# Products of constants that nothing reads, put into TensorE's waits of a vision tower's first attention

## The chip, the cores and the metric

The kernel runs on one core of one Trainium2 chip. The time is device microseconds from the start to the end of one execution, taken as the median of several; lower is better. A profiled execution of the same program gives the rows of the trace.

## The reference

The program is a small vision tower for 128 images of 96 x 96. A wavelet tokenizer makes 64 tokens of width 64 for each image, a class token is put ahead (65 tokens), and four residual layers follow, each on the layer-normed tokens: an attention by phases, a mixture of experts, a linear recurrence, and a transformer block with another mixture of experts. The change lies in the first attention, of which the position half and the combination matter here:

```python
def _pos_stream(x, base_phases, Wvp, bvp):
    ...
    value = x @ Wvp + bvp
    mem_real = jnp.cumsum(value * cos_p, axis=1)
    mem_imag = jnp.cumsum(value * sin_p, axis=1)
    retrieved = mem_real * cos_p + mem_imag * sin_p
    ...
gates = softmax(relu(x @ Wg1 + bg1) @ Wg2 + bg2)
combined = gates[:, :, 0:1] * pos_retrieved + gates[:, :, 1:2] * content_retrieved
normed = layernorm(combined) * ln_g + ln_b
return x + normed @ Wo + bo
```

## The kernel before

Each stage is a block of five instruction streams, one for each engine, in the order in which the code writes them; between blocks all engines meet at a barrier. Streams wait on each other by semaphores. Nothing reorders the work: what stands ahead in an engine's stream runs ahead.

All products are in float32. `early` is a tile of constants and weights that the tokenizer stage has loaded; its column ranges `ident` (a 128 x 128 identity) and `tokW` (128 x 512 weights of the tokenizer) are used by the change.

The first projection (`project0`) walks 13 tiles of 5 tokens x 128 images. VectorE centres and normalises a tile, ScalarE squares and GpSimd takes a power for the deviation, TensorE turns it round (`transposes`, psT), ScalarE copies it to `nT` (`keep_norm`), TensorE multiplies it by the first layer's weights (`first_layer`, psA) and the gates' (psG), ScalarE takes the tanh, TensorE multiplies once more (psB). On TensorE the stream begins with the transposes of tile 0, which wait for VectorE's first normalised tile.

The content stage (`content0`) walks 16 groups of 8 images and leaves the content half of the attention in `phi`.

The combining stage (`combine0`) walks the tokens in order: tile 0 is the class token, tiles 1 to 8 have 8 tokens each, so N is 9. For each tile:
- `position_values`: psP, the position values, as two products of 128 x 512 (one of 128 x 128 for tile 0)
- `sums` on VectorE: the running sums over tokens, eight chained instructions, one for each token, on psP
- `positions`: psQ, eight products of the running sums; it waits for the sums of its own tile
- `contents`: psC, the content half, sixteen products of 64 x 64
- ScalarE puts the gates on psC and psQ, VectorE mixes and normalises (`mixing`, `variance`, `normalise`, with a power on GpSimd)
- `turn`: psN, transposes of the normalised tile, and `projection`: psW, the output weights; VectorE adds psW to the tokens (`residual`). projection(g) waits for the residual of tile g-1, as psW has one buffer.

TensorE's loop sets the order around the change:

```python
for g in range(N + 2):
    if g + 1 < N:
        contents(g + 1)
    if 2 <= g:
        turn(g - 2)
    if g + 1 < N:
        positions(g + 1)
    if g + 2 < N:
        position_values(g + 2)
    if 2 <= g:
        projection(g - 2)
```

The same stage normalises the first tile of the next layer at its end (`centre_next` and its like). Then the first mixture of experts begins.

Of the kernel before, what the change touches and what calls it, by code (L numbers as in the profile page):

```python
# [41 lines left out]
class Room:  # L42
# [9 lines left out]
    def ps(self, name, rows, cols):  # L52

        banks = -(-cols // 512)
        return self.ctx.enter_context(self.nc.psum_tensor(f"{self.phase}_{name}", [rows, banks * 512], F32))
# [62 lines left out]
def over_width(per_token):  # L118

    return per_token.unsqueeze(2).to_broadcast([B, T, D])  # L120


def rstd_step(pool, stats, minus_half, rstd_asked, rstd_ready, n):
# [175 lines left out]
def project0(nc, early, c, h, n_all, minus_half, nT, phi, gate_diff):  # L299

    NG = 16
    with ExitStack() as ctx:
        room = Room(nc, ctx, "project0")
        sb, ps = room.sb, room.ps
# [5 lines left out]
        psT, psA, psB, psG = ps("psT", D, TOK), ps("psA", 128, TOK), ps("psB", 128, 1024), ps("psG", B, T * NG)  # L310
# [10 lines left out]
        with nc.Block() as block:  # L321
# [106 lines left out]
            @block.tensor  # L428
            def _(pe):
                def transposes(g):  # L430
                    pe.wait_ge(n_set, g + 1)
                    need(pe, nT_set, g)
                    for t in range(T):
                        last = pe.transpose(psT[:, t * B:(t + 1) * B], n_all[:, g * T + t, :], early[:, c["ident"]])
                    last.then_inc(T_mm, 1)

                def first_layer(g):
                    pe.wait_ge(nT_set, g + 1)
                    need(pe, tanh1_set, g)
                    for begin, n in pieces():  # L440
                        last = pe.matmul(psA[:, begin:begin + n], early[:, c["wkq1"]],
                                         nT[:, g * TOK + begin:g * TOK + begin + n], start=True, stop=True)
                    last.then_inc(A_mm, 1)

                def gates_layer(g):
                    need(pe, gate_p_set, g)
                    for t in range(T):
                        col = g * TOK + t * B
                        last = pe.matmul(psG[:, t, :], nT[:, col:col + B], early[:, c["wg1"]], start=True, stop=True)
                    last.then_inc(G_mm, 1)  # L450

                def second_layer(g):
                    pe.wait_ge(tanh1_set, g + 1)
                    need(pe, tanh2_set, g)
                    hidden = tanh1[g % 2][:, :].rearrange("p (t b) -> p t b", b=B)
                    for half in range(2):
                        for x in range(2):
                            rows = slice(D * x, D * x + D)
                            last = pe.matmul(psB[D * half:D * half + D, x, :], early[rows, c["wkq2"]][:, rows],
                                             hidden[rows, :, HALF_B * half:HALF_B * half + HALF_B], start=True, stop=True)  # L460
                    last.then_inc(B_mm, 1)

                transposes(0)
                for g in range(NT):
                    first_layer(g)
                    if g < NT - 1:
                        transposes(g + 1)
                    gates_layer(g)
                    if g >= 1:
                        second_layer(g - 1)  # L470
                second_layer(NT - 1)
# [173 lines left out]
def combine0(nc, early, c, h, nT, phi, gates, cs, cs_diag, late_in, first):  # L645
# [3 lines left out]
    N = len(TILES)  # L649
    with ExitStack() as ctx:  # L650
        room = Room(nc, ctx, "combine0")
        sb, ps = room.sb, room.ps
# [8 lines left out]
        psP = ps("psP", 128, W * B)  # L661
        psC, psQ, psW = ([ps(f"{name}{k}", B, W * D) for k in range(n)] for name, n in (("psC", 1), ("psQ", 2), ("psW", 1)))
        psN = ps("psN", 128, W // 2 * B)
        psC, psQ, psW = ([x[:, :].rearrange("b (t d) -> b t d", d=D) for x in y] for y in (psC, psQ, psW))
        (step, half_set, P_mm, z_set, Q_mm, C_mm, con_set, pos_set, mix_set, cen_set, sq_set, rstd_asked, rstd, normed_set,
         N_mm, NT_set, W_mm, added, next_centred, next_squared, next_asked, next_rstd, next_set, next_hi, next_lo) = room.sems(
# [2 lines left out]
        ident = early[:, c["ident"]]  # L669
# [4 lines left out]
        with nc.Block() as block:  # L674
# [155 lines left out]
            def _(pe):  # L830
# [27 lines left out]
                def turn(g):  # L858
                    n = TILES[g][1]
                    pe.wait_ge(normed_set, g + 1)  # L860
                    need(pe, NT_set, g)
                    if n == 1:
                        last = pe.transpose(psN[0:D, 0:B], normed[g % 2][:, 0, :], ident)
                    else:
                        for k in range(n // 2):
                            last = pe.transpose(psN[:, k * B:(k + 1) * B],
                                                normed[g % 2][:, 2 * k:2 * k + 2, :].rearrange("b t d -> b (t d)"), ident)
                    last.then_inc(N_mm, 1)
# [18 lines left out]
                for g in range(N + 2):  # L887
                    if g + 1 < N:
                        contents(g + 1)
                    if 2 <= g:  # L890
                        turn(g - 2)
                    if g + 1 < N:
                        positions(g + 1)
                    if g + 2 < N:
                        position_values(g + 2)
                    if 2 <= g:
                        projection(g - 2)


# [1522 lines left out]
```

## Time and profile before

| | us |
|---|---|
| median of 3 runs | 1137.13 (1136.37 to 1138.28) |
| the profiled execution's own time | 1146.28 |
| its span, first to last instruction | 1144.5 |
| TensorE's products busy, share of the span | 1049.8 (92%) |
| VectorE busy | 867.1 (76%) |
| ScalarE busy | 599.3 (52%) |
| GpSimd busy | 446.2 (39%) |
| mean granted TensorE clock, of full speed | 0.957 |

Busy times are sums of the engine's instructions. The granted clock is recorded as a share of 2.4 GHz; in the stretches of this trace it is 1.00 or 0.50, and a mean between them is a stretch that holds both. In the names of the trace PE is TensorE, DVE VectorE, ACT ScalarE and POOL GpSimd. One float32 product shows as two matmul records.

### The profile page before, as it was taken

The page shows a single profiled execution, that of the slowest core. Times are in us where ns is not written, and L with a number is a line of the kernel's source. Part 1 is how long each engine was busy: PE and PEld are TensorE (multiplying, and loading weights), DVE is VectorE, ACT ScalarE, POOL GpSimd, SP SyncE. Part 2 cuts the span into 40 slices and gives each one's busy share as a digit, 9 for nine tenths or more (in the row PEclk, how much of TensorE's full clock was granted, in tenths as well). Part 3 has the DMA queues.
Part 4 walks back from the last instruction along what each step waited for, and adds up shares of the span by engine and source line. Part 5 has one row for each costly group of instructions (what it writes and reads, how often), then busy time and mean ns, then how long its engine had stood idle before and what let it go on. Part 6 is the DMA issues. An engine that isn't in the chain of part 4 may idle for free. (4 is left out here: it accounts for less than half of the span.)

```text
span 1144.5 us, 24225 instructions
## 1 busy us (share of the span) xinstructions
PE 1049.8 (92%) x8559; PEld 770.7 (67%) x8559; DVE 867.1 (76%) x2076; ACT 599.3 (52%) x1295; POOL 446.2 (39%) x597
## 2 busy tenths in 40 slices
PE   7697888789999999999789989987999999999996
PEld 2376756567777777776665557765777777777775
DVE  2786948867777777778879689966788887877876
ACT  2375735555556555666334457764554545545542
POOL 3224302303444344434347377723133343333332
PEclk9897978889999999999899989998999999999999
DMA  8200000000000000000000000000000000000000
GB/s 239 111 1 2 2 1 1 1 1 2 1 2 1 2 1 1 1 1 1 1 1 1 1 2 3 3 2 1 2 6 7 7 7 13 7 6 7 7 7 12
DMA packets 3456, 13.59 MB, mean 12 GB/s; under 512 B 400, under 2 KB 2192, under 8 KB 2960
## 3 DMA queue, kind: packets, MB, share of 16 engines
q1 hardware_dynamic: 3056, 8.00, 2.4%
q0 software_dynamic: 288, 4.11, 0.9%
q8 instruction: 69, 1.13, 0.4%
q14 instruction: 43, 0.35, 0.1%
HBM read 9.98 MB, written 2.13 MB: 11 GB/s over the span
## 5 line engine op out<-in xcount | busy, mean ns | idle before, releaser
L1489 PE MATMUL moe_psU<-moe_nT_parts,moe_w_hi 128*128 128x320 f32 x988 | 325.0, 339 | 4.0 <-DVE moe_hid L1392 2.3
L1489 PE MATMUL moe_psU<-moe_nT_parts,moe_w_lo 128*128 128x320 f32 x988 | 297.1, 311 | 0.0
L1489 PEld LDWEIGHTS moe_psU<-moe_nT_parts,moe_w_hi 128*128 128x128 f32 x988 | 188.1, 190 | 59.6 <-issue 50.1
L1489 PEld LDWEIGHTS moe_psU<-moe_nT_parts,moe_w_lo 128*128 128x128 f32 x988 | 188.8, 191 | 0.0
L1386 DVE TENSOR_TENSOR moe_hid<-moe_psU,moe_silu 128x320 f32<-128x320 f32 x286 | 139.3, 491 | 56.5 <-ACT moe_silu L1160 49.0
L1070 POOL TENSOR_TENSOR moe_sum<-moe_scaled 128x256 f32<-128x256 f32 x124 | 94.9, 765 | 163.6 <-DVE moe_scaled L1376 163.4
L1160 ACT ACTIVATE moe_silu<-moe_psU 128x320 f32<-128x320 f32 x286 | 125.2, 438 | 56.8 <-PE moe_psU L1489 44.6
L1165 ACT ACTIVATE moe_hid<-moe_psU,middle 128x320 f32<-128x320 f32 x260 | 129.3, 526 | 31.1 <-PE moe_psU L1489 28.9
L1392 DVE TENSOR_SCALAR moe_hid<-moe_psU,middle 128x320 f32<-128x320 f32 x156 | 85.5, 549 | 55.5 <-PE moe_psU L1489 54.6
L1500 PE MATMUL moe_psY<-moe_hid,late 128*64 128x320 f32 x832 | 123.5, 439 | 0.9 <-DVE moe_hid L1386 0.9
L1500 PE MATMUL moe_psY<-moe_hid,middle 128*64 128x320 f32 x832 | 123.5, 439 | 0.7 <-ACT moe_hid L1165 0.7
L126 POOL TENSOR_TENSOR moe_stats<-moe_stats,minus_half 128x5 f32<-128x5 f32 x26 | 30.5, 1172 | 223.7 <-DVE moe_stats L1267 223.7
L1151 ACT COPY moe_y<-moe_psY 128x640 f32<-128x640 f32 x52 | 36.0, 693 | 107.5 <-PE moe_psY L1500 107.5
L1376 DVE TENSOR_TENSOR moe_scaled<-moe_psM,moe_weights 128x512 f32<-128x512 f32 x123 | 84.0, 683 | 10.4 <-PE moe_psM L1513 8.8
L1500 PEld LDWEIGHTS moe_psY<-moe_hid,middle 128*64 128x64 f32 x832 | 55.3, 136 | 49.8 <-issue 9.8
L1500 PEld LDWEIGHTS moe_psY<-moe_hid,late 128*64 128x64 f32 x832 | 55.3, 136 | 49.6 <-issue 10.6
L2006 POOL COPY attention_keys_b<-attention_keys 32x520 f32<-32x520 f32 x60 | 74.8, 1247 | 33.5 <-PE heads_psS L2030 18.3
L1149 ACT ACTIVATE moe_y<-moe_psY,middle 128x640 f32<-128x640 f32 x52 | 41.3, 795 | 88.2 <-PE moe_psY L1500 88.2
L1513 PE MATMUL moe_psM<-early,moe_y 128*128 128x128 f32 x492 | 73.8, 273 | 0.8 <-ACT moe_y L1151 0.8
L1072 POOL TENSOR_TENSOR moe_sum<-moe_sum 128x128 f32<-128x128 f32 x124 | 57.4, 463 | 22.1 <-POOL moe_sum L1070 22.1
L1513 PEld LDWEIGHTS moe_psM<-early,moe_y 128*128 128x128 f32 x492 | 59.9, 140 | 3.5 <-ACT moe_y L1151 1.3
L2128 ACT COPY heads_probT<-heads_psP 65x512 f32<-65x512 f32 x64 | 34.2, 584 | 29.1 <-PE heads_psP L2039 29.1
(342 smaller groups left out, 1908.1 us busy)
## 6 DMA issues: line engine op xcount, KB each, us to landing
images<-in_x SPq DMA_DIRECT2D x8, 576.0 KB, 10.9
late<-in_late POOLq DMA_DIRECT2D x1, 2456.5 KB, 11.8
out_tokens<-h SPq DMA_DIRECT2D x13, 160.0 KB, 1.8
middle<-in_middle POOLq DMA_DIRECT2D x1, 1554.0 KB, 6.7
early<-in_early SPq DMA_DIRECT2D x1, 1043.0 KB, 18.9
early<-in_early SPq DMA_DIRECT2D x1, 80.0 KB, 2.0
```

What stands on the lines that cost most here:

```text
L1070: chain.link(pool.tensor_tensor(sum4[:, t, :], scaled[:, t, 0:4 * D], scaled[:, t, 4 * D:8 * D], ALU.add))
L1072: chain.link(pool.tensor_tensor(sum2[:, t, :], sum4[:, t, 0:2 * D], sum4[:, t, 2 * D:4 * D], ALU.add))
L1149: ins = act.activation(dst, psY, ACT.Identity, bias=late[:, c["b2"]][:, p:p + 1])
L1160: act.activation(sil[bank][:, :], psU[u % 2][:, 0:HALF], ACT.Silu).then_inc(hid_act, 1)
L1165: act.activation(hid[hid_of[u]][:, :], psU[u % 4][:, 0:HALF], ACT.Relu, bias=late[:, c["b1"]][:, k:k + 1]).then_inc(hid_act, 1)
L1376: dve.tensor_tensor(scaled[:, t, :].rearrange("b (e d) -> b e d", e=E), turned_bank(t, ending).rearrange("b (e d) -> b e d", e=E), weights ...
L1386: dve.tensor_tensor(hid[hid_of[u]][:, :], psU[2 + gate_bank[u]][:, 0:HALF], sil[gate_bank[u]][:, :], ALU.mult).then_inc(hid_dve, 1)
L1392: dve.tensor_scalar(hid[hid_of[u]][:, :], psU[u % 4][:, 0:HALF], late[:, c["b1"]][:, k:k + 1], 0.0, ALU.add, ALU.max).then_inc(hid_dve, 1)
L1489: last = pe.matmul(psum[:, 0:HALF], w[:, col:col + SPLIT], moving, start=(part == 0), stop=(part == 1))
L1500: last = pe.matmul(psY[64 * side:64 * side + 64, half, :], w[:, block_at, :], hid[hid_of[u]][:, :], start=start, stop=stop)
L1513: last = pe.transpose(turned_bank(t, ending)[:, p * 128:(p + 1) * 128], y[slot][:, p, t * B:(t + 1) * B], ident)
L2006: ins = pool.tensor_copy(kb[i % 2][rows, :, hd, :].rearrange("p b t -> p t b"), by_token(kx)[rows, :, i * BG:(i + 1) * BG])
```

## The change

A helper multiplies two ranges of constants into a PSUM bank, n times, with no wait and no signal. It is called at three places of TensorE's stream: at the beginning of the first projection (3 products, into psA ahead of its first use), ahead of `positions(g + 1)` of the combining stage for g of 0 to 3 (2, 2, 2 and 1 products, into a new bank psX), and ahead of `projection(g - 2)` for g of N-2 and N-1 (1 and 2 products). No instruction reads what they write.

```diff
--- before.py
+++ after.py
@@ -118,6 +118,12 @@
 def over_width(per_token):
 
     return per_token.unsqueeze(2).to_broadcast([B, T, D])
+
+
+def products_unread(pe, psum, early, c, n):
+
+    for _ in range(n):
+        pe.matmul(psum[:, 0:512], early[:, c["ident"]], early[:, c["tokW"]], start=True, stop=True)
 
 
 def rstd_step(pool, stats, minus_half, rstd_asked, rstd_ready, n):
@@ -460,6 +466,7 @@
                                              hidden[rows, :, HALF_B * half:HALF_B * half + HALF_B], start=True, stop=True)
                     last.then_inc(B_mm, 1)
 
+                products_unread(pe, psA, early, c, 3)
                 transposes(0)
                 for g in range(NT):
                     first_layer(g)
@@ -661,6 +668,8 @@
         psP = ps("psP", 128, W * B)
         psC, psQ, psW = ([ps(f"{name}{k}", B, W * D) for k in range(n)] for name, n in (("psC", 1), ("psQ", 2), ("psW", 1)))
         psN = ps("psN", 128, W // 2 * B)
+        psX = ps("psX", 128, 512)
+        UNREAD, UNREAD_END = {0: 2, 1: 2, 2: 2, 3: 1}, {N - 2: 1, N - 1: 2}
         psC, psQ, psW = ([x[:, :].rearrange("b (t d) -> b t d", d=D) for x in y] for y in (psC, psQ, psW))
         (step, half_set, P_mm, z_set, Q_mm, C_mm, con_set, pos_set, mix_set, cen_set, sq_set, rstd_asked, rstd, normed_set,
          N_mm, NT_set, W_mm, added, next_centred, next_squared, next_asked, next_rstd, next_set, next_hi, next_lo) = room.sems(
@@ -889,11 +898,13 @@
                         contents(g + 1)
                     if 2 <= g:
                         turn(g - 2)
+                    products_unread(pe, psX, early, c, UNREAD.get(g, 0))
                     if g + 1 < N:
                         positions(g + 1)
                     if g + 2 < N:
                         position_values(g + 2)
                     if 2 <= g:
+                        products_unread(pe, psX, early, c, UNREAD_END.get(g, 0))
                         projection(g - 2)
```

On TensorE at the beginning of the first projection, ahead of the transposes psT, there stand before:

```order
L188 UNCONDITIONAL_BRANCH
L428 UNCONDITIONAL_BRANCH
L434 MATMUL project_psT<-early,n_all 64x128 x5
L441 MATMUL project_psA<-attention_nT,early 128x512
L441 MATMUL project_psA<-attention_nT,early 128x128
```

and with the change:

```order
L194 UNCONDITIONAL_BRANCH
L434 UNCONDITIONAL_BRANCH
L126 MATMUL project_psA<-early 128x512 x3
L440 MATMUL project_psT<-early,n_all 64x128 x5
L447 MATMUL project_psA<-attention_nT,early 128x512
L447 MATMUL project_psA<-attention_nT,early 128x128
```

The three products come between the block's entry and the first transposes, which wait for VectorE; the rest of the stream keeps its order, under other line numbers.

On TensorE in the combining stage, from the contents of tile 1 to the positions psQ of tile 3, there stand before:

```order
L846 MATMUL combine_psC<-early,attention_phi 64x64 x16
L855 MATMUL combine_psQ<-attention_cs_diag,combine_running 128x64 x8
L836 MATMUL combine_psP<-attention_nT,early 128x512 x2
L846 MATMUL combine_psC<-early,attention_phi 64x64 x16
L855 MATMUL combine_psQ<-attention_cs_diag,combine_running 128x64 x8
L836 MATMUL combine_psP<-attention_nT,early 128x512 x2
L846 MATMUL combine_psC<-early,attention_phi 64x64 x16
L863 MATMUL combine_psN<-early,combine_normed 64x128
L855 MATMUL combine_psQ<-attention_cs_diag,combine_running 128x64 x8
```

and with the change:

```order
L855 MATMUL combine_psC<-early,attention_phi 64x64 x16
L126 MATMUL combine_psX<-early 128x512 x2
L864 MATMUL combine_psQ<-attention_cs_diag,combine_running 128x64 x8
L845 MATMUL combine_psP<-attention_nT,early 128x512 x2
L855 MATMUL combine_psC<-early,attention_phi 64x64 x16
L126 MATMUL combine_psX<-early 128x512 x2
L864 MATMUL combine_psQ<-attention_cs_diag,combine_running 128x64 x8
L845 MATMUL combine_psP<-attention_nT,early 128x512 x2
L855 MATMUL combine_psC<-early,attention_phi 64x64 x16
L872 MATMUL combine_psN<-early,combine_normed 64x128
L126 MATMUL combine_psX<-early 128x512 x2
L864 MATMUL combine_psQ<-attention_cs_diag,combine_running 128x64 x8
```

Each pair of products on psX lies between the last work that is ready and psQ, which waits for VectorE's running sums.

On TensorE at the last tiles, from the transposes of tile 5, through the positions of tile 8, to the transposes of tile 7, there stand before:

```order
L866 MATMUL combine_psN<-early,combine_normed 128x128 x4
L855 MATMUL combine_psQ<-attention_cs_diag,combine_running 128x64 x8
L879 MATMUL combine_psW<-early,combine_normedT 128x128 x4
L866 MATMUL combine_psN<-early,combine_normed 128x128 x4
L879 MATMUL combine_psW<-early,combine_normedT 128x128 x4
L866 MATMUL combine_psN<-early,combine_normed 128x128 x4
```

and with the change:

```order
L875 MATMUL combine_psN<-early,combine_normed 128x128 x4
L864 MATMUL combine_psQ<-attention_cs_diag,combine_running 128x64 x8
L126 MATMUL combine_psX<-early 128x512
L888 MATMUL combine_psW<-early,combine_normedT 128x128 x4
L875 MATMUL combine_psN<-early,combine_normed 128x128 x4
L126 MATMUL combine_psX<-early 128x512 x2
L888 MATMUL combine_psW<-early,combine_normedT 128x128 x4
L875 MATMUL combine_psN<-early,combine_normed 128x128 x4
```

The single product comes ahead of projection 5 and the pair ahead of projection 6, both of which wait for VectorE's residual.

## Rows read from the trace of the kernel before

**Rows 1.** Page of the kernel before: span, and the granted clock in 40 slices.
```profile
span 1144.5 us, 24225 instructions
...
PEclk9897978889999999999899989998999999999999
```

**Rows 2.** Windows: us, PE, PEld, DVE, ACT, POOL busy (count), granted clock, DMA share, GB/s.
```profile
93.00:106.70 13.70, 9.13 (x100) 7.91 (x93) 8.65 (x22) 7.66 (x13) 6.96 (x9) 0.50 0.00 0
...
154.50:157.90 3.40, 1.62 (x29) 1.49 (x27) 2.94 (x11) 1.75 (x8) 0.00 (x0) 1.00 0.00 0
157.90:164.70 6.80, 6.80 (x41) 4.26 (x42) 1.34 (x5) 2.00 (x9) 0.00 (x0) 0.50 0.01 2
...
168.10:171.50 3.40, 3.40 (x7) 1.31 (x6) 1.11 (x4) 2.26 (x9) 0.00 (x0) 0.50 0.00 0
...
174.90:181.80 6.90, 6.82 (x20) 4.59 (x20) 3.64 (x8) 2.37 (x10) 2.02 (x1) 0.51 0.00 1
...
232.90:243.20 10.30, 8.09 (x30) 7.29 (x30) 6.51 (x16) 6.04 (x12) 0.62 (x4) 0.50 0.00 0
```

**Rows 3.** Timeline, TensorE, first tiles: start, length, engine, line, operation, [idle before, releaser].
```profile
149.93 3.73 PE L836 MATMUL combine_psP<-attention_nT,early 128*128 128x512 f32 x4
153.59 1.53 PE L846 MATMUL combine_psC<-early,attention_phi 64*64 64x64 f32 x32
156.90 2.81 PE L855 MATMUL combine_psQ<-attention_cs_diag,combine_running 128*128 128x64 f32 x16 [1.78 <-DVE combine_running L700]
...
166.37 2.12 PE L855 MATMUL combine_psQ<-attention_cs_diag,combine_running 128*128 128x64 f32 x16 [1.39 <-DVE combine_running L700]
...
174.99 3.68 PE L855 MATMUL combine_psQ<-attention_cs_diag,combine_running 128*128 128x64 f32 x16 [1.84 <-DVE combine_running L700]
...
185.19 2.00 PE L855 MATMUL combine_psQ<-attention_cs_diag,combine_running 128*128 128x64 f32 x16 [1.12 <-DVE combine_running L700]
187.02 1.94 PE L836 MATMUL combine_psP<-attention_nT,early 128*128 128x512 f32 x4
...
192.18 2.00 PE L855 MATMUL combine_psQ<-attention_cs_diag,combine_running 128*128 128x64 f32 x16 [0.67 <-DVE combine_running L700]
```

**Rows 4.** Timeline, TensorE and GpSimd, last tiles of the combining stage.
```profile
218.53 1.33 PE L879 MATMUL combine_psW<-early,combine_normedT 128*128 128x128 f32 x8 [1.98 <-DVE h L736]
...
223.31 2.05 PE L879 MATMUL combine_psW<-early,combine_normedT 128*128 128x128 f32 x8 [2.59 <-DVE h L736]
...
224.65 1.64 POOL L681 TENSOR_TENSOR combine_stats<-combine_stats,combine_halves 128x8 f32<-128x8 f32 x1 [3.15 <-DVE combine_stats L724]
...
227.08 1.16 PE L879 MATMUL combine_psW<-early,combine_normedT 128*128 128x128 f32 x8 [0.87 <-ACT combine_normedT L803]
...
228.08 0.60 PE L866 MATMUL combine_psN<-early,combine_normed 128*128 128x128 f32 x4
```

**Rows 5.** Waits, 148 to 232: in total, how many, the longest.
```profile
DVE combine_running L700 <- PE combine_psP L836: 15.6, 4, 5.4
```

**Rows 6.** Windows, first projection's beginning.
```profile
42.60:48.70 6.10, 5.30 (x19) 3.53 (x19) 3.30 (x9) 2.42 (x5) 3.30 (x3) 0.50 0.00 0
```

**Rows 7.** Timeline, first projection's beginning, VectorE, ScalarE and TensorE.
```profile
37.35 0.49 DVE L335 TENSOR_REDUCE project_stats<-h 128x5 f32<-128x320 f32 x1 [2.35 <-PEq L188]
...
42.62 1.27 PE L434 MATMUL project_psT<-early,n_all 128*64 128x128 f32 x5 [8.35 <-DVE n_all L347]
...
44.67 2.50 PE L441 MATMUL project_psA<-attention_nT,early 128*128 128x512 f32 x4 [0.77 <-ACT attention_nT L399]
...
45.32 0.47 ACT L395 ACTIVATE project_sq<-project_cen 128x320 f32<-128x320 f32 x1 [0.70 <-DVE project_cen L337]
...
47.21 0.70 ACT L404 ACTIVATE project_tanh<-project_psA 128x640 f32<-128x640 f32 x1 [1.42 <-PE project_psA L441]
...
49.37 1.33 PE L441 MATMUL project_psA<-attention_nT,early 128*128 128x512 f32 x4
...
50.53 0.71 PE L434 MATMUL project_psT<-early,n_all 128*64 128x128 f32 x5
```

## The prediction

> **What bounds the kernel now.** I read the page first: a span of 1144.5 us, and in the row of 40 slices a granted TensorE clock below full speed in a few early slices, with TensorE's busy digits dipping there too [rows 1]. The chain that ended last covers the expert stages near the end only, so it says nothing of the first 250 us; what a us is worth there is read stage by stage, since the stages follow one another behind barriers. Then I cut the stretch around the edits where the granted clock changes [rows 2]. In the combining stage it is 0.50 (1.2 of 2.4 GHz) from 157.9 to 164.7, from 168.1 to 171.5 and from 174.9 to 181.8, and TensorE works nearly throughout these. Each begins within psQ or at its start, and each psQ was preceded by an idle wait of 1.78, 1.39 and 1.84 us on VectorE's running sums; the clock comes back in or behind the long psP products [rows 2, 3]. It is low once more among the last tiles, where projection 6 takes 2.05 us and projection 7 takes 1.16 [rows 4].
>
> Who pays? The list of waits: VectorE's running sums waited 15.6 us for psP, in four waits [rows 5]. So a tile is one loop: psQ, psP (two 128x512 products), eight chained sums on VectorE, the next psQ. Its length, from psQ to psQ, is 9.47, 8.62 and 10.20 us for the first three full tiles and 6.99 us for the next, which runs at full clock (starts 156.90, 166.37, 174.99, 185.19, 192.18) [rows 3]. psP alone is 3.73 us at half clock and 1.94 at full.
>
> In the first projection TensorE also works at 0.50, from 42.6 to 48.7 [rows 6], after an idle time that its first transposes end at 42.62; from 49.37 on the psA products take 1.33 instead of 2.50 us [rows 7].
>
> **The products themselves.** Thirteen 128x512 products, whose nearest row is psP of the same shape: 0.97 us each at full clock, 1.87 at half [rows 3]. They have no waits and post nothing; only TensorE's own queue stands behind them. Their reads, weights and bank touch no other engine's data.
>
> **Projection, three products.** The stage opens at about 37.3 (VectorE's first instruction, 37.35), and the transposes wait for the first normalised tile until 42.62: 5.27 us [rows 7]. Three products take 2.9 us at full clock and 5.6 at half, so they cost between nothing and 0.33 us; I take nothing, as the clock at 37.4 is still full. What they give: if the clock is full at 42.62, transposes take 0.71 instead of 1.27 us, ScalarE's copy (psA's wait of 0.77) follows, and psA runs from 42.62 + 0.71 + 0.77 = 44.10 to about 45.45. Then something else is late: ScalarE's square at 45.32 takes 0.47 us, tanh (0.70) and the second copy (about as long) come behind it, ending near 47.2, and psA of tile 1 starts there, not at 49.37 [rows 7]. That is 2.1 us. From there TensorE is the bound of the stage with no idle time in its rows, so the 2.1 us are kept to the barrier. Bounds: 0 (the clock is down again at 42.62) and 2.1; I take 2.1.
>
> **First tiles, seven products.** Two stand ahead of psQ of tiles 1, 2 and 3, one ahead of tile 4. The clock is back at 154.5, before the first two are reached at 155.1 (psC's 1.53 us from 153.59), so these take at most 1.94 us in a wait of 1.78 [rows 2, 3]: 0.16 us over at worst. The idle time that preceded the fall at 157.9 is now filled. At full clock a tile's loop is 6.99 us, of which psQ, psP and psC use about 5, leaving 2.0 us for 1.94 us of products; the third has one small transpose more, the fourth the 1.12 us wait for one product of 0.97 [rows 3]. Sum: 9.47 + 8.62 + 10.20 - 3 x 6.99 = 7.3 us. What is late next is VectorE: from tile 4 on its own work fills the loop, which is why I count nothing behind it. Bounds: 0 and 7.3; I take 7.3, because the row of 6.99 is the same loop with the clock up.
>
> **Last tiles, three products.** One stands ahead of projection 5, whose wait is 1.98 us (0.97 or 1.87: hidden), two ahead of projection 6, whose wait is 2.59 us (1.94 hidden, 3.73 not) [rows 4]. With the clock up, projection 6 takes 1.16 instead of 2.05 us and the transposes behind it 0.60, where half clock by the same ratio makes 1.06 [rows 4]. Not all of these 1.35 us arrive: the last tile's normalisation waits for GpSimd's power, done at 224.65 + 1.64 = 226.29 whatever the clock, so the last transposes can start near 227.05, not at 228.08 [rows 4]. I take 1.0, bounds 0 and 1.35.
>
> **Sum.** 2.1 + 7.3 + 1.0 = 10.4 us. The profiled execution took 1146.28 us, 9.15 above the median of the three runs (1137.13); the sum makes it 1135.9, and the same us off the median give **1126.7**.
>
> **What the shift does elsewhere.** Later stages keep half-clock stretches that no product fills: the content stage's opening (93.0 to 106.7) and the expert stage's (232.9 to 243.2) [rows 2]. Everything now arrives some us earlier, and the clock may fall or rise at another point of the work. TensorE is busy for 9.13 and 8.09 us in those two stretches; at full clock throughout the work would need about half, but part of it waits for others. I bound each at plus or minus 2.5 us and take 0.
>
> **Rivals.**
> 1. *The projection's clock falls again* between the last product and the transposes, or before psA. Then its 2.1 us are not had: 1128.8. For it: with products at full clock, 37.35 + 2.9 = 40.25, some 2.4 us of idle time remain ahead of the transposes, more than in the three waits above. Against: it is less than half of today's 5.27 us, and dense products stand ahead of it.
> 2. *The tiles were held elsewhere.* VectorE or ScalarE takes the place of psP, or the clock still falls at one of the waits, and half or less of the 7.3 us comes: 1130.4 to 1134. Against: the four waits of 15.6 us on psP.
> 3. *Slower: the clock does not follow these waits.* If it stays low where the products run, they overrun: 3.73 - 1.78, 3.73 - 1.39, 3.73 - 1.84, 1.87 - 1.12, 3.73 - 2.59 and 0.33 make 1.95 + 2.34 + 1.89 + 0.75 + 1.14 + 0.33 = 8.4 us on the loop psQ-psP-sums: 1145.5. It decides at the first pair: 0.97 or 1.87 us each. Against: the clock is full at 154.5 before that pair, and it rose in work of just this shape. The Trainium skill (TensorE: Matmul & The Clock Gate, "Why this matters for your kernels") warns only of long idle gaps between bursts of matmuls; gaps as short as these three would by that rule leave the clock up, so that filling them could lift nothing and the third rival would be what is left. The trace disagrees with the rule: it fell after waits of 1.78, 1.39 and 1.84 us [rows 2, 3].
> 4. *Given back.* The 10.4 us come, but a later opening runs longer at half clock by the 2.5 us and more above, with rival 1 beside it: 1129 to 1132.
>
> **Numbers.** A measurement of this kernel can tell about 0.2% (2.3 us) from no change. Forecast 0.62, rival 1 0.14, rival 2 0.10, rival 4 0.07, no change for a reason not seen 0.04, rival 3 0.03. The range takes the forecast less about 4 us (both openings gain, in part) to the forecast plus 4.8 (rival 1 and one opening losing): 1122.5 to 1131.5; it leaves out most of rival 2, rival 3 and no change, under 0.2. Faster by over 0.2% is everything down to 1134.8: 0.92; within it 0.05; slower 0.03.
>
> **What would show it.** Right: the clock at 1.00 from about the first pair of products to the tail of the stage; the new products near 0.9 us each; psQ to psQ at about 7 us from tile 1 on; VectorE's wait on psP gone after the first; the projection's psA of tile 1 some 2 us nearer to its stage's start. Wrong: products of 1.8 us, psQ released by the products and not by the sums, or psP still at 3.7 us with the pairs in place.

## The result and the profile after

The changed kernel takes 1132.8 us on the median of 20 executions (1129.73 to 1138.35); the kernel before takes 1137.58 on 20 executions taken with them (1133.77 to 1146.93). The ratio is 0.9954, with a 95% interval of 0.9934 to 0.9973: faster by 0.46%, or 5.2 us (the two medians differ by 4.8). Ratios with intervals, here and below, leave out the few executions over 1.5% above the fastest of their kernel, and can differ a little from the quotient of the medians. The forecast was 1126.7 in a range of 1122.5 to 1131.5: the right sign, and half the size. The result lies above the range.

The profiled execution of the changed kernel is 9.7 us shorter than that of the kernel before (1134.8 against 1144.5 [rows 1]), nearly the 10.4 of the sum. The profile's pair and the medians tell different things, and that is what the experiments are about.

The granted clock by stretch in the changed kernel's profile (columns as in [rows 2]):

```profile
37.30:42.30 5.00, 2.81 (x6) 1.06 (x6) 4.68 (x16) 1.18 (x4) 1.33 (x3) 1.00 0.00 0
42.30:52.50 10.20, 9.11 (x30) 6.22 (x31) 5.63 (x17) 3.44 (x6) 3.59 (x3) 0.52 0.00 0
...
149.70:223.60 73.90, 62.89 (x543) 43.14 (x543) 60.12 (x144) 39.81 (x150) 17.51 (x11) 1.00 0.00 1
223.60:233.90 10.30, 8.25 (x31) 7.45 (x32) 6.90 (x17) 6.04 (x12) 1.01 (x4) 0.50 0.00 0
```

From the combining stage's entry (149.7) to its end no fall is left, where [rows 2] had three among the first tiles. But in the first projection the clock is at half speed from 42.7 to 52.9 (0.4 us later than the row is cut), and TensorE is busy for 9.11 of the row's 10.2 us. In the kernel before it was so from 38.4 to 48.7, and the first 4.2 us of that lay in idle time, with no TensorE product:

```profile
38.40:42.60 4.20, 0.00 (x0) 0.00 (x0) 3.96 (x14) 1.27 (x3) 1.54 (x2) 0.50 0.00 0
```

The first tiles on TensorE, in the same profile (start, length, line, operation, idle time before):

```profile
153.84 1.98 PE L126 MATMUL combine_psX<-early 128*128 128x512 f32 x4
156.06 2.00 PE L864 MATMUL combine_psQ<-attention_cs_diag,combine_running 128*128 128x64 f32 x16 [0.24 <-DVE combine_running L709]
157.90 1.94 PE L845 MATMUL combine_psP<-attention_nT,early 128*128 128x512 f32 x4
...
160.84 1.98 PE L126 MATMUL combine_psX<-early 128*128 128x512 f32 x4
162.98 2.00 PE L864 MATMUL combine_psQ<-attention_cs_diag,combine_running 128*128 128x64 f32 x16 [0.16 <-DVE combine_running L709]
...
169.90 2.00 PE L864 MATMUL combine_psQ<-attention_cs_diag,combine_running 128*128 128x64 f32 x16
...
176.83 2.00 PE L864 MATMUL combine_psQ<-attention_cs_diag,combine_running 128*128 128x64 f32 x16 [0.27 <-DVE combine_running L709]
```

The pairs on psX take 0.94 to 0.99 us for each product, and TensorE still idles for 0.24, 0.16 and no us between them and psQ. From psQ to psQ it is 6.92, 6.92 and 6.93 us, where [rows 3] had 9.47, 8.62 and 10.20. VectorE waits less for psP (in total, how many waits, the longest):

```profile
DVE combine_running L709 <- PE combine_psP L845: 6.1, 3, 2.8
```

It was 15.6 us in four waits [rows 5]. The last tiles:

```profile
206.18 2.00 PE L864 MATMUL combine_psQ<-attention_cs_diag,combine_running 128*128 128x64 f32 x16 [0.68 <-DVE combine_running L709]
...
211.56 1.88 PE L126 MATMUL combine_psX<-early 128*128 128x512 f32 x4
214.95 1.13 PE L888 MATMUL combine_psW<-early,combine_normedT 128*128 128x128 f32 x8 [1.51 <-DVE h L745]
...
224.12 1.33 PE L1469 MATMUL moe_psM<-early,first_tile 128*128 128x128 f32 x5 [2.73 <-DVEq L1440]
```

Projection 6 takes 1.13 instead of 2.05 us [rows 4]; from psQ of tile 8 to the expert stage's first product it is 17.94 us, 1.3 less than before. The projection's beginning:

```profile
37.34 2.81 PE L126 MATMUL project_psA<-early 128*128 128x512 f32 x6 [3.29 <-PEq L194]
42.61 1.25 PE L440 MATMUL project_psT<-early,n_all 128*64 128x128 f32 x5 [2.46 <-DVE n_all L353]
44.64 2.50 PE L447 MATMUL project_psA<-attention_nT,early 128*128 128x512 f32 x4 [0.78 <-ACT attention_nT L405]
...
50.00 2.48 PE L447 MATMUL project_psA<-attention_nT,early 128*128 128x512 f32 x4
```

Here the forecast failed. The three products run at full clock and end at 40.15; TensorE then idles for 2.46 us; the transposes take 1.25 us and psA 2.50, as before. psA of tile 1 starts at 50.00, not at 47.2, and not even at the 49.37 of [rows 7].

So in this pair of executions the tiles gave 7.5 us (28.29 against 20.77 from psQ of tile 1 to psQ of tile 4) and the tail 1.3; the projection lost 1.9; and the stage's entry, where no product was added, gave 2.3 more (psP of tile 0 to psQ of tile 1 took 6.34 instead of 8.66 us), as the clock had not fallen there this time.

### The profile page after: what moved, and what is told of

Read it like the earlier page. It is cut to its first block and busy times, and to the rows that moved or that the text cites. A ratio compares the mean times of both kernels' runs of the same rounds, so it can differ in the third digit from the quotient of the medians.

```text
span 1134.8 us, 24277 instructions
## 1 busy us (share of the span) xinstructions
PE 1050.7 (93%) x8585; PEld 768.8 (68%) x8585; DVE 868.4 (77%) x2076; ACT 599.6 (53%) x1295; POOL 446.4 (39%) x597
## 3 DMA queue, kind: packets, MB, share of 16 engines
q8 instruction: 69, 1.13, 0.4%
## 5 line engine op out<-in xcount | busy, mean ns | idle before, releaser
L1387 DVE TENSOR_TENSOR moe_scaled<-moe_psM,moe_weights 128x512 f32<-128x512 f32 x123 | 83.9, 683 | 10.4 <-PE moe_psM L1524 8.8
L1524 PEld LDWEIGHTS moe_psM<-early,moe_y 128*128 128x128 f32 x492 | 59.9, 139 | 3.4 <-ACT moe_y L1162 1.3
```

Source lines behind the costliest of these rows:

```text
L1387: dve.tensor_tensor(scaled[:, t, :].rearrange("b (e d) -> b e d", e=E), turned_bank(t, ending).rearrange("b (e d) -> b e d", e=E), weights ...
L1524: last = pe.transpose(turned_bank(t, ending)[:, p * 128:(p + 1) * 128], y[slot][:, p, t * B:(t + 1) * B], ident)
```

## The experiments

Two theories stood against each other. **A**: the clock falls at other points of the work in each execution, the forecast's profile was one of the heavy ones, and the products earn what a fall costs times how often it comes. **B**: the profile of before was typical (its 9 us above the median being the cost of profiling), and some term doesn't hold.

Three lengths, each a difference of two starts on TensorE's timeline, stand for the three places: first transposes to the content stage's first psV (*projection*), psP of tile 0 to psQ of tile 4 (*first tiles*), psQ of tile 8 to the expert stage's first product (*tail*). Each profile is one execution. Products that stand in a place are counted in brackets. The projection's length begins with the transposes, so a delay of the transposes themselves is not in it.

| profile | projection | first tiles | tail |
|---|---|---|---|
| kernel before (of the forecast) | 55.00 | 36.95 | 19.26 |
| before_again | 54.95 | 27.10 | 17.94 |
| before_look1 | 54.99 | 36.94 | 19.26 |
| before_look2 | 54.99 | 36.94 | 19.28 |
| only_projection | 59.92 (3) | 27.10 | 17.94 |
| projection_look1 | 52.45 (3) | 36.95 | 19.28 |
| projection_look2 | 52.45 (3) | 27.11 | 20.19 |
| only_tiles | 55.01 | 27.10 (7) | 17.93 |
| only_tail | 54.98 | 31.07 | 17.97 (3) |
| no_projection | 54.99 | 29.41 (7) | 17.94 (3) |
| changed kernel | 56.87 (3) | 27.11 (7) | 17.94 (3) |
| after_again | 52.45 (3) | 28.79 (7) | 17.94 (3) |
| after_look1 | 59.96 (3) | 27.11 (7) | 17.94 (3) |
| after_look2 | 52.45 (3) | 28.55 (7) | 17.94 (3) |
| projection_five | 52.45 (5) | 29.41 (7) | 17.94 (3) |
| fill_content | 52.33 (5) | 28.78 (7) | 17.94 (3) |

### The kernel before again: before_again, before_look1, before_look2

No edit.

> The kernel before, unchanged, to see how far one execution of it stands from another. Theory A (the sum was made on an execution that is not typical): the granted clock of single executions spreads, most lie above the 0.957 of the profiled one, and the longer an execution, the lower its clock; this profile shows another set of half-clock stretches, and the first three full tiles take less than the 28.3 us of the earlier profile. Theory B (the profiled execution was typical and the profile itself costs 9 us): the clock is 0.957 in nearly every execution, and the three tiles take 28.3 us again within 1 us.

> One more execution of the kernel before, for how its losses spread. Theory A (each execution meets the clock's moments elsewhere): psP of tile 0 to psQ of tile 4 takes anything from 27.1 (no fall) to 37 us (the profile of the forecast), mostly under 32; first transposes to first psV of the content stage 55 us, as in the five profiles without products there. Theory B: 37 us as in the forecast's profile.

> As the look before it: 27.1 to 37 us from psP of tile 0 to psQ of tile 4 by theory A, and not the same value as in the other looks; 37 us by theory B.

Measured: before_again 1139.94 us (12 executions, 1135.33 to 1150.73). Its profiled execution is the fastest of these 12, so a profile does not cost 9 us. The two other executions took 1147.47 and 1147.74. Three profiles, two pictures: light (first tiles 27.1 us) and heavy (36.9). In before_again, psQ of tiles 1 to 4:

```profile
155.27 2.00 PE L855 MATMUL combine_psQ<-attention_cs_diag,combine_running 128*128 128x64 f32 x16 [2.16 <-DVE combine_running L700]
...
162.19 2.00 PE L855 MATMUL combine_psQ<-attention_cs_diag,combine_running 128*128 128x64 f32 x16 [2.07 <-DVE combine_running L700]
...
169.10 2.00 PE L855 MATMUL combine_psQ<-attention_cs_diag,combine_running 128*128 128x64 f32 x16 [1.84 <-DVE combine_running L700]
...
176.02 2.00 PE L855 MATMUL combine_psQ<-attention_cs_diag,combine_running 128*128 128x64 f32 x16 [1.12 <-DVE combine_running L700]
```

and the granted clock of that execution:

```profile
107.00:209.30 102.30, 81.97 (x1166) 65.25 (x1164) 87.25 (x195) 60.66 (x178) 31.65 (x29) 1.00 0.01 2
```

The tiles walk at 6.92 us with no product in their waits, and the clock is 1.00 from 107 to 209.3, through waits of 2.16, 2.07 and 1.84 us. In before_look1 the same rows read:

```profile
158.14 2.84 PE L855 MATMUL combine_psQ<-attention_cs_diag,combine_running 128*128 128x64 f32 x16 [1.79 <-DVE combine_running L700]
...
167.65 2.17 PE L855 MATMUL combine_psQ<-attention_cs_diag,combine_running 128*128 128x64 f32 x16 [1.41 <-DVE combine_running L700]
...
176.25 3.67 PE L855 MATMUL combine_psQ<-attention_cs_diag,combine_running 128*128 128x64 f32 x16 [1.84 <-DVE combine_running L700]
...
186.42 2.00 PE L855 MATMUL combine_psQ<-attention_cs_diag,combine_running 128*128 128x64 f32 x16 [1.12 <-DVE combine_running L700]
```

That is 9.51, 8.60 and 10.17 us, the forecast's picture within 0.04. Theory B falls, as before_again is light and profiling does not cost the 9 us, though its 37 us for the first tiles came in the two other executions. A's "mostly under 32" and its other value in each execution fall too: three of the four profiles of this program show the heavy picture. Between the forecast's execution and before_again, 10.95 us apart, the first tiles differ by 9.85 us and the tail by 1.32: nearly all of the difference lies there. Of 108 executions of the kernel before that were timed beside the others, 15 took 1146.28 us (the forecast's execution) or longer, and the median was 1139.3. The heavy picture came more often in the profiles than such long executions in the times; why, the runs don't tell.

### One part at a time: only_projection, only_tiles, only_tail

Each is the changed kernel with the other calls taken out, for example:

```diff
-                products_unread(pe, psA, early, c, 3)
...
-        UNREAD, UNREAD_END = {0: 2, 1: 2, 2: 2, 3: 1}, {N - 2: 1, N - 1: 2}
+        UNREAD, UNREAD_END = {0: 2, 1: 2, 2: 2, 3: 1}, {}
```

> Only the three products at the first projection's beginning. The forecast's term was 2.1 us. Theory A (the clock falls again in the 2.4 us of idle time that the three products leave): no gain on the median, 0 within 1 us, and in the profile the transposes and the psA of tile 0 take 1.27 and 2.50 us. Theory B (the term holds): 2.1 us less, psA of tile 0 at 1.35 us.

> Only the seven products ahead of psQ of tiles 1 to 4. The forecast's term was 7.3 us. Theory A (most executions of the kernel before lose less in these tiles than the profiled one): 3 to 5 us less on the median, with the tiles at 6.9 to 7.0 us each in this profile. Theory B: 7.3 us less on the median. If neither, VectorE holds the tiles and they stay above 8 us.

> Only the three products of the last tiles. The forecast's term was 1.0 us. Theory A: under 1 us, not to be told from nothing at this noise, as the clock does not fall in the last tiles of every execution. Theory B: 1.0 us less. From psQ of tile 8 to the expert stage's first product it was 19.26 us in the kernel before's profile and 17.94 in the changed one's.

Measured: medians of 1140.62, 1138.27 and 1137.20 us beside 1140.11 of the kernel before; as ratios to it 0.9974 [0.9933, 1.0015], 0.9965 [0.9931, 0.9999] and 0.9982 [0.9943, 1.0021]. Single parts are near the limit of what 12 executions tell apart. The tiles' part is 4.0 us by its ratio, where A had it, and 1.8 by the medians; its interval (0.1 to 7.9 us) by itself excludes neither A's 3 to 5 us nor the forecast's 7.3. Its longest execution took 1143.42 us, the 35 of the kernel before beside it up to 1151.15. The others can't be told from nothing. The profile of only_projection shows the worst of the projection's outcomes, 59.92 us.

### With and without the projection's products: after_again, no_projection, projection_five

```diff
-                products_unread(pe, psA, early, c, 3)
+                products_unread(pe, psA, early, c, 5)
```

(projection_five; no_projection has no such line.)

> The changed kernel again, as the yardstick of this set. Theory A (what the tiles' products do is to keep executions from the chain of falling clocks that begins where the clock falls at the combining stage's entry): a median 3 to 6 us below the kernel before, no execution over 1143, and in the profile the tiles at 6.9 us again. Theory B (the sum of the forecast on a typical execution): 10 us below.

> The changed kernel without the three products at the projection's beginning. Theory A (three products put off the clock's fall and with it its rise, to 52.5 and 58.6 in the two profiles that have them against 48.7 to 49.3 in those that have not): as fast as the changed kernel or up to 3 us faster on the median. Theory B (they win 2.1 us): 2.1 us slower than the changed kernel.

> The changed kernel with five products at the projection's beginning instead of three, 4.7 us at full clock in 5.27 us of wait. Theory A (the 2.46 us of idle time that three leave let the clock fall): the clock stays at 1.00 through the transposes, psA of tile 1 starts near 47.2, and the median is 2 to 4 us below the changed kernel. Theory B (the clock falls there whatever stands ahead): psA of tile 0 takes 2.50 us again.

Measured on one chip: after_again 1134.42 us, 0.9954 [0.9927, 0.9980]; no_projection 1136.42, 0.9984 [0.9964, 1.0004]; projection_five 1132.92, 0.9948 [0.9924, 0.9973]. A's guess for no_projection was wrong: without the three products the median was 2.0 us longer, not shorter, though the intervals overlap. This version holds the tiles' and the tail's products, for which the forecast had 7.3 + 1.0 us; its ratio gives them 1.8 us, and 4.1 at most; the medians differ by 3.0. Its tiles in the profile:

```profile
157.43 2.00 PE L863 MATMUL combine_psQ<-attention_cs_diag,combine_running 128*128 128x64 f32 x16
...
164.35 2.00 PE L863 MATMUL combine_psQ<-attention_cs_diag,combine_running 128*128 128x64 f32 x16 [0.16 <-DVE combine_running L708]
...
171.27 2.00 PE L863 MATMUL combine_psQ<-attention_cs_diag,combine_running 128*128 128x64 f32 x16
...
178.19 2.00 PE L863 MATMUL combine_psQ<-attention_cs_diag,combine_running 128*128 128x64 f32 x16 [0.26 <-DVE combine_running L708]
```

The clock had fallen at the entry here too, and still no tile took longer than 6.92. So it was in all nine profiles with these products: 6.89 to 6.93 us for each of the three tiles. With the products a fall at the entry costs its own 1.4 to 2.3 us (28.55 to 29.41 in the table), without them 4.0 to 9.9 (31.07 and 36.95) in five profiles.

With five products the projection's beginning reads:

```profile
41.06 4.53 PE L126 MATMUL project_psA<-early 128*128 128x512 f32 x10 [1.05 <-PEq L194]
46.33 0.74 PE L440 MATMUL project_psT<-early,n_all 128*64 128x128 f32 x5 [0.74 <-DVE n_all L353]
47.84 1.35 PE L447 MATMUL project_psA<-attention_nT,early 128*128 128x512 f32 x4 [0.78 <-ACT attention_nT L405]
...
50.72 1.35 PE L447 MATMUL project_psA<-attention_nT,early 128*128 128x512 f32 x4
```

The products end at 45.59, the transposes take 0.74 us, psA 1.35, and psA of tile 1 starts 4.39 us behind the first transposes instead of 6.75 [rows 7]. The projection took 52.3 to 52.5 us in all three profiles with five products. That the products held the clock is not shown by it: in projection_five the clock had fallen earlier, in the tokenizer stage (0.51 from 20.0 to 34.0), and in the two others it was down while the products ran, at a cost that fill_all shows below.

### Three products go both ways: after_look1, after_look2, projection_look1, projection_look2

No edit against the changed kernel and only_projection.

> One more execution of the changed kernel. Theory A: first transposes to first psV of the content stage is 52.4 us where the clock stays up behind the three products and 56.9 or more where it falls in the idle time behind them; psQ to psQ is 6.9 us for tiles 1 to 4 in any case, and psP of tile 0 to psQ of tile 4 is between 27.1 and 29.4 us. Theory B (the projection's term holds): 52.4 to 52.9 us in every look.

> As the look before it. Theory A: 52.4, or 56.9 and more, for the projection; 27.1 to 29.4 us for the first tiles. Theory B: 52.4 to 52.9 us for the projection.

> One more execution with the projection's three products alone. Theory A: the projection at 52.4 us, or at 56.9 and more; the first tiles, which have no products here, at anything from 27.1 to 37 us. Theory B: the projection at 52.4 to 52.9 us.

> As the look before it. Theory A: the projection at 52.4 us, or at 56.9 and more; the first tiles at 27.1 to 37 us. Theory B: the projection at 52.4 to 52.9 us.

Measured, one execution each: 1138.82, 1130.51, 1142.20 and 1136.17 us; one of the kernel before beside them took 1135.11. The good outcome, in after_look2:

```profile
36.92 4.51 PE L126 MATMUL project_psA<-early 128*128 128x512 f32 x6 [3.00 <-PEq L194]
42.20 0.74 PE L440 MATMUL project_psT<-early,n_all 128*64 128x128 f32 x5 [0.77 <-DVE n_all L353]
43.71 1.35 PE L447 MATMUL project_psA<-attention_nT,early 128*128 128x512 f32 x4 [0.77 <-ACT attention_nT L405]
...
46.59 1.35 PE L447 MATMUL project_psA<-attention_nT,early 128*128 128x512 f32 x4
```

The three products took 4.51 us: the clock fell while they ran, they ran on at half clock in a wait that costs nothing, and the clock was up again when the transposes came. The bad one, in after_look1, and the clock around it:

```profile
36.91 2.81 PE L126 MATMUL project_psA<-early 128*128 128x512 f32 x6 [3.12 <-PEq L194]
42.19 1.27 PE L440 MATMUL project_psT<-early,n_all 128*64 128x128 f32 x5 [2.46 <-DVE n_all L353]
44.24 2.50 PE L447 MATMUL project_psA<-attention_nT,early 128*128 128x512 f32 x4 [0.78 <-ACT attention_nT L405]
...
49.59 2.48 PE L447 MATMUL project_psA<-attention_nT,early 128*128 128x512 f32 x4
```

```profile
37.00:42.00 5.00, 2.72 (x6) 0.94 (x6) 4.72 (x16) 1.30 (x4) 1.38 (x2) 1.00 0.00 0
42.00:59.10 17.10, 16.14 (x58) 10.98 (x59) 9.24 (x26) 6.28 (x12) 4.63 (x4) 0.50 0.00 0
```

The products ran at full clock and were done at 39.72; the clock fell at 42, when the work arrived, and stayed at half speed for 17.1 us of work. Seven profiles have the three products: four times 52.45 us, 2.5 less than the 55.0 without products; once 56.87; twice 59.9. In the four good ones the products took 4.27 to 4.51 us, in the three bad ones 2.81: it is good where the clock is down while they run, and bad where it falls behind them. Theory A's two outcomes are there, and its bad one has two sizes.

### Is it the stage's entry: entry_filled

The kernel before with two products at the end of the content stage, into a bank of its own:

```diff
+                products_unread(pe, psX, early, c, 1)
                 outputs(NBG - 1)
+                products_unread(pe, psX, early, c, 1)
```

> The kernel before with two products at the end of the content stage, one ahead of its last outputs and one behind, and none of the change's. Theory A (the tiles' falls follow from the fall at the combining stage's entry): no fall near 147.6, psP of tile 0 to psQ of tile 4 takes 27.1 us and not 31 or 37, no execution over 1143, and much of the changed kernel's gain without any product in the tiles. Theory B (the waits of 1.4 to 1.8 us in the tiles are the cause by themselves): the tiles fall as before, 31 to 37 us.

Measured: 1144.36 us (12 executions, up to 1156.63), 1.0033 [1.0001, 1.0065]: slower, by an interval that just leaves out 1. The clock, and two psQ:

```profile
146.00:172.90 26.90, 19.86 (x218) 13.54 (x214) 16.20 (x44) 10.89 (x46) 2.17 (x3) 1.00 0.01 2
172.90:176.40 3.50, 3.50 (x6) 1.17 (x4) 2.10 (x6) 2.27 (x9) 0.85 (x1) 0.52 0.01 2
...
210.50:224.10 13.60, 8.73 (x36) 7.59 (x36) 10.63 (x22) 5.13 (x14) 4.13 (x3) 0.50 0.00 1
```

```profile
170.77 2.00 PE L864 MATMUL combine_psQ<-attention_cs_diag,combine_running 128*128 128x64 f32 x16 [1.84 <-DVE combine_running L709]
...
179.02 2.00 PE L864 MATMUL combine_psQ<-attention_cs_diag,combine_running 128*128 128x64 f32 x16 [0.86 <-DVE combine_running L709]
```

The entry's fall was gone, yet the clock fell among the tiles, at 172.9, and once more in the last ones: the interval from 170.77 is 8.25 us, and the tail 20.20. So the clock can fall among the tiles without a fall at the entry, and A's guess that all follows from the entry is refuted. In the five profiles of the table without tile products where it fell at the entry, though, it always fell again among the tiles, and in the three where it did not, never up to psQ of tile 4. The two go together; that one brings the other is not shown. Why this version is slower than the kernel before stays open: one profile shows 1.3 and 2.3 us lost in these two places and 2.0 in the projection, where the edit adds nothing, but not what its six executions over 1146 us lost.

### More waits filled: fill_content, fill_all

Both have the changed kernel's tiles and tail, and five products in the projection. fill_content puts one product ahead of the projection's last second layer, two behind it and one at the content stage's beginning; fill_all adds entry_filled's two and a pair behind the last projection:

```diff
+                products_unread(pe, psX, early, c, 1)
                 second_layer(NT - 1)
+                products_unread(pe, psX, early, c, 2)
...
+                products_unread(pe, psX, early, c, 1)
                 values(0)
...
                         projection(g - 2)
+                products_unread(pe, psX, early, c, 2)
```

> The changed kernel with five products at the projection's beginning, and further ones at the content stage's opening: one ahead of the projection's last second layer, two behind it, one at the content stage's beginning, into banks of their own. Theory A (a place costs what the clock's fall there takes, and dense products ahead of a barrier keep it up): the content stage's first psV takes 1.1 and not 2.0 us, first psV to psP of tile 0 is 1 to 2.5 us under 50, and the median is 1 to 3 us below the changed kernel's. Theory B (the barrier's wait lets the clock fall anyway): 50 us again, no gain.

> The same, and also two products at the content stage's end and two behind the combining stage's last projection. Theory A: no fall of the clock from the projection's beginning to the expert stage's first products, psP of tile 0 to psQ of tile 4 at 27.1 us, the expert stage's first product to its first second-layer product under 10 us, 3 to 6 us below the changed kernel on the median, if the pair behind the last projection doesn't delay the barrier. Theory B: the clock falls at the barriers whatever stands ahead, and the median is the changed kernel's within 2 us.

Measured: fill_content 1132.11 us, 0.9938 [0.9908, 0.9967]; fill_all 1132.78, 0.9920 [0.9890, 0.9950], the kernel before beside them 1140.6. These are the best ratios of the study, below both kernels, but not told apart from the changed kernel's 0.9954. The content stage's opening was a miss: first psV takes 1.16 instead of 2.02 us, yet from there to psP of tile 0 it is 50.60 and 50.71 us, as without (48.4 to 50.8 in the other profiles). In fill_content:

```profile
95.31 1.16 PE L569 MATMUL content_psV<-early,content_nT_batches 128*65 128x64 f32 x16
97.29 0.69 PE L578 MATMUL content_psS<-content_query_feat,content_key_feat 64*65 64x65 f32 x16 [0.82 <-ACT content_query_feat L544]
98.95 1.73 PE L569 MATMUL content_psV<-early,content_nT_batches 128*65 128x64 f32 x16 [0.98 <-ACT content_values L550]
```

TensorE now waits for ScalarE, and the clock falls with the second psV (1.73 us) instead of ahead of the first. The five products have a cost too, outside the table's projection. In fill_all:

```profile
39.92 7.56 PE L126 MATMUL project_psA<-early 128*128 128x512 f32 x10 [3.38 <-PEq L194]
47.32 0.71 PE L441 MATMUL project_psT<-early,n_all 128*64 128x128 f32 x5
```

They ran at half clock in part and took 7.56 us (6.23 in fill_content). The transposes follow with no idle time, 7.40 and 6.06 us behind the first product, where it is 5.27 in projection_five: the work began 2.1 and 0.8 us late. fill_all's combining stage keeps its clock from the entry to the end, and loses it with the expert stage's first products all the same:

```profile
150.00:226.70 76.70, 65.38 (x552) 44.29 (x552) 60.86 (x146) 41.22 (x154) 17.96 (x14) 1.00 0.00 1
226.70:233.60 6.90, 6.64 (x25) 6.24 (x25) 5.50 (x14) 4.59 (x10) 0.00 (x0) 0.52 0.01 2
```

Its first tiles take 27.08 us; the last pair lengthens the tail to 18.36.

## Why the prediction came out at half its size

**The step that failed** is the transfer from the profile to the median: "The profiled execution took 1146.28 us, 9.15 above the median of the three runs (1137.13); ... the same us off the median give 1126.7". The 7.3 us were what the tiles lose in *that* execution. The 9 us by which it stood above the median were such losses, not a constant beside them: before_again, the fastest of its 12, has none of them in its first tiles, and a shorter execution has less of them to give back. In the times, no_projection gives the tiles' and the tail's products 1.8 us by its ratio (at most 4.1), not 8.3. The term itself held in its own kind of execution (36.95 without products against 27.1 to 29.4 with them). Averaged over the eight profiles without tile products the first tiles take 32.52 us, over eight with them (the table) 28.28: 4.2 us, not 7.3. From psQ of tile 1 to psQ of tile 4 alone, as the forecast counted, it is 24.73 and 20.75: 4.0 us.

**The projection's 2.1 us**: right in size where it comes (2.5), but rival 1 came in three of seven profiles, and its price was wrong. It was put at "not had", 0; it costs 1.9 or 4.9 us. A later fall is a later rise: the stretch at half clock, from 38.4 to 48.7 and partly in idle time before, lies from 42.7 to 52.9 and on the work in the changed kernel's first profile. Over seven profiles with three products the mean is 55.22 us; over the eight of the kernel before's opening (the seven of the table and entry_filled's 57.03) it is 55.24. The mean is nothing in this place. The content stage behind it, up to psP of tile 0, took 49.87 us on the mean of the seven and 50.61 of the eight. The times suggest some gain (no_projection against after_again, 2.0 us), within their noise.

**The tail's 1.0 us** held: 18.9 us on the mean of the eight profiles of the table without its products (17.93 to 20.19), 17.94 with them.

Together 0.0 + 4.2 + 0.9 = 5.1 us, against 5.2 measured; an agreement so close is partly luck. Four of the eight profiles without tile products are heavy, while 15 of 108 executions were as long as the forecast's; no_projection's 1.8 us is less than 4.2 + 0.9; and places outside the sum moved as well, the content stage by the 0.7 us above and everything from the expert stage's first product on between 908.1 and 910.7 us. How the 5.2 us split among the places stays open.

**The other steps.** The products cost nothing in the tiles, as forecast: about 0.93 us each at full clock, and the tiles are as long as in before_again, which has none. VectorE is the next bound, with 6.98 to 6.99 and then 7.46 us for each tile in both kernels. The measured time lies where rival 2 (held elsewhere) had it, but its mechanism did not come: the tiles walk at 6.9 us. Rival 3 (the clock does not follow) did not come. The advice quoted with rival 3 is to leave no long idle gap between bursts of matmuls (the Trainium skill, TensorE: Matmul & The Clock Gate, "Why this matters for your kernels"). That waits as short as these leave the clock up holds in before_again, with three waits of 1.84 to 2.16 us and no fall, and not in before_look1, with falls after waits of 1.79, 1.41 and 1.84: the length of a wait alone doesn't decide. The Trainium skill says on the same page, in Part 1 on the clock gate, that the number of slow products at a kernel's start is run-variable. The profiles show the like in the middle of a kernel: 27.10, 31.07 and 36.95 us for the same instructions. That sentence stood against taking one profile's falls for every execution's, and the forecast did not weigh it.

## What to carry to other kernels

A profile is one execution. Where its own time stands well off the median, find out which of its losses make the difference before a term is worked out from them: they come in some executions only, and a change that removes them earns their mean. Several profiles of the kernel before cost little and tell this at once.

Filled waits are not alike. Between the tiles, where the products reach nearly to the work (0.3 us of idle time or less), no tile was lengthened in nine profiles. At the projection's beginning the filling did not keep the clock up: three products, which at full clock leave 2.5 us of idle time ahead of the work, had the fall behind them and on the work in three of seven profiles. Five did not in three, but in two of these they ran partly at half clock and delayed the work by 0.8 and 2.1 us. Three profiles are too few to call five better.

## What the runs showed of the hardware

The clock's falls can lie at other points of the work in another execution of one program. Where it fell at the combining stage's entry, the first tiles cost 31 to 37 us, where it did not 27.1, in the eight profiles of the table that have no products there; with the entry filled, one fall came among the tiles all the same (28.43). The half-clock stretch in the first projection was 10.2 us long in the kernel before and in the changed one's first profile, but 17.1 in after_look1, with TensorE busy for 16.1 of it. And the kernel before with two products more at the content stage's end came out slower, by an interval that just leaves out 1 (1.0033 [1.0001, 1.0065]), which is not explained.
